# A four-layer graph network: the first layer's leaky ReLU moved from VectorE to ScalarE, and the order of all engines laid anew

**Profiler page.** How to read it: one execution, slowest core, us unless ns; L and a number is a source line. 1 busy time by engine, 2 the same in 40 slices (tenths; PEclk the granted TensorE clock), 3 DMA queues, 4 the chain that set the end, 5 groups by cost and what they waited for, 6 DMA issues and landing times.

```text
span 116.1 us, 2488 instructions; the slowest of 8 cores (115.0 to 116.1 us)
## 1 busy us (share of the span) xinstructions
PE 106.2 (91%) x956; PEld 97.5 (84%) x956; DVE 81.4 (70%) x240; ACT 63.0 (54%) x142; POOL 18.2 (16%) x34
## 2 busy tenths in 40 slices
PE   5989999999999999998999997799999999999920
PEld 5989999999999997987879685598999999999700
DVE  0152444797869657865979799999797755449991
ACT  2534343521773928654567694384559486976300
POOL 6000610000400300020220002220211300005370
PEclk9999999999999999999999999999999999999995
DMA  2999988700000000000000000000000000000405
GB/s 49 219 269 316 275 236 168 251 2 0 3 6 0 0 6 0 0 8 0 0 0 0 6 0 0 0 6 3 0 0 0 0 6 0 0 0 0 160 21 181
DMA packets 5462, 6.35 MB, mean 55 GB/s; under 512 B 838, under 2 KB 4166, under 8 KB 5452
## 3 DMA queue, kind: packets, MB, share of 16 engines
q1 hardware_dynamic: 5020, 5.68, 17.3%
q10 hardware_dynamic: 432, 0.53, 2.1%
HBM read 5.16 MB, written 1.05 MB: 54 GB/s over the span
## 4 chain that ended last, share of the span: by engine, by line
PE 69%; DVE 17%; ACT 4%; DMA 4%; POOL 2%; issue 1%; POOLq 0%; DVEq 0%
PE ps L357 9%; PE ps L358 9%; PE ps L359 9%; PE ps L387 6%; PE ps L523 4%; DMA w_raw<-in_wraw 4%; DVE st L1095 3%; PE ps L458 3%; PE ps L480 3%; PE ps L588 3%; PE ps L593 3%; PE ps L380 3%; PE ps L589 3%; DVE space L1117 3%; POOL rs L1434 2%; PE ps L641 2%
## 5 line engine op out<-in xcount | busy, mean ns | idle before, releaser
L1434 POOL TENSOR_TENSOR rs<-ve,neg_half 128x2 f32<-128x2 f32 (+1 forms) x20 | 14.0, 706 | 84.5 <-DVE ve L1110 84.5
L357 PE MATMUL ps<-w_hi,split 128*128 128x256 f32 (+2 forms) x64 | 20.4, 318 | 0.5 <-ACT w_hi L859 0.5
L358 PE MATMUL ps<-w_lo,split 128*128 128x256 f32 (+2 forms) x64 | 19.0, 297 | 0.0
L359 PE MATMUL ps<-w_hi,split 128*128 128x256 f32 (+2 forms) x64 | 18.9, 296 | 0.0
L1117 DVE TENSOR_SCALAR space<-space,mv,rs 128x256 f32<-128x256 f32 x32 | 11.9, 407 | 3.3 <-POOL rs L1434 3.0
L864 ACT ACTIVATE space<-ps 128x512 f32<-128x512 f32 x20 | 11.5, 597 | 4.5 <-PE ps L458 2.0
L357 PEld LDWEIGHTS ps<-w_hi,split 128*128 128x128 f32 x64 | 12.3, 192 | 1.0 <-ACT w_hi L859 0.8
L1095 DVE BATCH_NORM_STATS2 st<-space 128x6 f32<-128x256 f32 x32 | 12.3, 416 | 0.2
L358 PEld LDWEIGHTS ps<-w_lo,split 128*128 128x128 f32 x64 | 12.3, 191 | 0.2
L359 PEld LDWEIGHTS ps<-w_hi,split 128*128 128x128 f32 x64 | 12.2, 191 | 0.0
L1199 DVE TENSOR_TENSOR space<-ps,space 128x1024 f32<-128x1024 f32 x8 | 9.6, 1219 | 2.8 <-PE ps L523 2.8
(11 more groups left out here) (94 smaller groups left out, 232.8 us busy)
## 6 DMA issues: line engine op xcount, KB each, us to landing
w_raw<-in_wraw SPq DMA_DIRECT2D x5, 256.0 KB, 7.6
space<-in_x SPq DMA_DIRECT2D x4, 256.0 KB, 6.3
out<-space SPq DMA_DIRECT2D x8, 128.0 KB, 1.9
space<-in_xT SPq DMA_DIRECT2D x3, 256.0 KB, 7.0
space<-in_aT SPq DMA_DIRECT2D x4, 128.0 KB, 7.1
w_raw<-in_wraw SPq DMA_DIRECT2D x1, 384.0 KB, 7.2
wv_cols<-in_wvT ACTq DMA_DIRECT2D x1, 262.5 KB, 6.1
w_raw<-in_wraw ACTq DMA_DIRECT2D x2, 128.0 KB, 4.5
```

What stands on the lines that cost most here:

```text
L357: pe.matmul(dst, left[1], right[0], start=start, stop=False, skip_group_check=True)
L358: pe.matmul(dst, left[0], right[1], start=False, stop=False, skip_group_check=True)
L359: return pe.matmul(dst, left[0], right[0], start=False, stop=stop, skip_group_check=True)
L1434: pool.tensor_tensor(t.rs[n][:, part], t.ve[n][:, part], neg_half[:, part], ALU.pow)\
```

**Timings so far.**

- Time, median of 3: 118.75 us (118.31 to 120.99)
- The profiled execution's own time: 117.89 us
- Its span on the slowest core: 116.1 us
- TensorE busy: 106.2 us (91%)
- VectorE busy: 81.4 us (70%)
- ScalarE busy: 63.0 us (54%)
- GpSimd busy: 18.2 us (16%)
- Chain that ended last: TensorE 69%, VectorE 17%, ScalarE 4%, DMA 4%

**Computes.**

```python
def _L0_gnn_ref(X, A, Wv, bv, aw, ab, Wk, bk):
    Xw = X @ Wv + bv
    sj = Xw @ aw[:d, 0]
    si = Xw @ aw[d:, 0]
    e = jax.nn.leaky_relu(sj[:, None, :] + si[:, :, None] + ab[0], negative_slope=0.2)
    alpha_matrix = A * jnp.exp(e)
    transition = alpha_matrix / (jnp.sum(alpha_matrix, axis=-1, keepdims=True) + 1e-12)
    H = jnp.zeros(X.shape[:-1] + (d,), dtype=X.dtype)
    Xk = X
    for k in range(Wk.shape[0]):
        H = H + Xk @ Wk[k] + bk[k]
        Xk = jnp.einsum('bij,bjd->bid', transition, Xk)
    return jax.nn.relu(H)
...
x = _layernorm(x + _L0_gnn_ref(x, adj, ...))
x = _layernorm(x + _L1_gnn_ref(x, adj, ...))
x = _layernorm(x + _L2_gnn_ref(x, adj, ...))
x = _layernorm(x + _L3_gnn_ref(x, adj, ...))
```

**Patch.** The first layer's leaky ReLU leaves VectorE. Before, VectorE read the row term from the bank, added the constant and the column term (one pass over 128x256), and took the larger of the sum and 0.2 times it (a second pass). Now VectorE adds the constant to the column term alone (two columns, `sj`), and ScalarE reads the row term from the bank, adds `sj` as its per-partition bias and applies the Prelu, one instruction for each of the lane's two graphs. The buffer `zsum` is gone. Beside that, the sequences of TensorE, ScalarE and VectorE are laid anew over the whole kernel, and two steps of GpSimd change places. The work on TensorE is the same, in another order. Shown are the new functions and the stretches of the sequences around the first two layers; later stretches are permuted in the same way.

```diff
-        self.zsum = first.take(G, P)
...
+        self.sj = sb(f"sj{n}", [P, G])
...
 TensorE
             a_y2(l0, 0)
+            has_consts()
             a_y2(l0, 1)
             a_y2(l1, 0)
-            has_consts()
+            a_y2(l1, 1)
+            a_si(l0)
             a_xw1(l1, 0)
+            a_xw1(l1, 1)
             has_weights(2)
-            a_si(l0)
-            a_y2(l1, 1)
-            a_xw1(l1, 1)
             has_bias_rows()
+            a_rsum(l0)
+            a_si(l1)
             a_xw0(l0, 0)
-            a_rsum(l0)
+            a_xw0(l0, 1)
+            a_rt(l0)
             a_xw0(l1, 0)
-            a_rt(l0)
-            a_xw0(l0, 1)
-            a_si(l1)
...
             a_xht(l0, 0)
-            a_xht(l1, 0)
             a_xht(l0, 1)
-            a_xht(l1, 1)
-            a_x1t(l3)
+            a_xpt(l3)
+            has_weights(4)
             a_xh(l0)
             a_xp(l2)
-            a_xh(l1)
-            a_xpt(l3)
-            a_xct(l2)
             a_xp(l3)
             a_xct(l3)
+            has_weights(5)
+            a_scores(l2, l3, 0)
+            a_xht(l1, 0)
+            a_xht(l1, 1)
             b_x2t(l0)
-            a_scores(l2, l3, 0)
-            b_x2t(l1)
-            has_weights(4)
+            a_xh(l1)
+            a_scores(l2, l3, 1)
             b_qkv(l0, 0)
             b_qkv(l0, 1)
-            a_scores(l2, l3, 1)
-            c_ak(l0)
-            b_qkv(l1, 0)
-            c_wt(l0)
-            has_weights(6)
-            has_weights(5)
             a_xht(l2, 0)
             a_xht(l2, 1)
...
 ScalarE
+            def a_leaky(t):
+
+                act.wait_ge(si_mm, t.at(1))
+                act.wait_ge(sj_ready, t.at(1))
+                for b in range(G):
+                    op = act.activation(t.zrelu[:, b, :], t.side[:, 0, b * P:(b + 1) * P], ACT.Prelu,
+                                        bias=t.sj[:, b:b + 1], alpha=SLOPE)
+                op.then_inc(zrelu_ready, 1)
...
             a_y2(l0)
+            a_leaky(l0)
             xa_hi(l2)
             a_exp(l0)
             a_y2(l1)
+            a_leaky(l1)
             xa_hi(l3)
...
 VectorE
-            def a_z(t):
-
-                dve.wait_ge(si_mm, t.at(1))
+            def a_sj(t):
+
+                dve.wait_ge(y2_ready, t.at(1))
                 dve.wait_ge(z_const_ready, 1)
-                s_i = t.side[:, 0, 0:G * P].rearrange("p (b n) -> p b n", b=G)
-                dve.scalar_tensor_tensor(t.zsum, s_i, z_const[:, 0:1],
-                                         t.y2[:, :, D:D + 1].broadcast_to([P, G, P]),
-                                         ALU.add, ALU.add).then_inc(zsum_ready, 1)
-
-                dve.wait_ge(zsum_ready, t.at(1))
-                dve.scalar_tensor_tensor(t.zrelu, t.zsum, SLOPE, t.zsum, ALU.mult, ALU.max)\
-                   .then_inc(zrelu_ready, 1)
+                dve.tensor_scalar(t.sj[:], t.y2[:, :, D], z_const[:, 0:1], None, ALU.add).then_inc(sj_ready, 1)
...
             a_sum(1, l0)
-            a_sum(1, l1)
             norm_stats(1, l0)
             norm_aggr(1, l0)
+            lo_of_weights(5)
             norm_eps(1, l0)
+            norm_rows(1, l0)
+            a_scores(l2, 0)
+            a_scores(l3, 0)
+            b_x2_lo(l0)
+            a_sum(1, l1)
+            a_scores(l2, 1)
             norm_stats(1, l1)
             norm_aggr(1, l1)
+            lo_of_weights(6)
             norm_eps(1, l1)
```

More of the change, by code:

```diff
@@ L228, in build @@
         si_mm = sem("si_mm")
-        zsum_ready = sem("zsum_ready")
+        sj_ready = sem("sj_ready")
         zrelu_ready = sem("zrelu_ready")
@@ L704, in _ @@
             a_ty2(l0)
+            has_c()
             a_rsum(l1)
-            a_si(l2)
             a_xw0(l1, 1)
@@ L709, in _ @@
             a_tz(l0)
-            has_c()
+            a_si(l2)
+            a_xw1(l2, 0)
             a_ty2(l1)
             a_y2(l3, 0)
+            a_y2(l3, 1)
             a_rsum(l2)
             a_tz(l1)
+            a_si(l3)
+            a_xw1(l3, 0)
             a_rt(l2)
-            a_xw1(l2, 0)
-            a_y2(l3, 1)
             has_weights(3)
+            a_x1t(l0)
             a_xw1(l2, 1)
+            a_xw0(l2, 0)
             a_ty2(l2)
-            a_si(l3)
-            a_xw0(l2, 0)
-            a_x1t(l0)
+            a_xw1(l3, 1)
             a_xw0(l2, 1)
+            a_rsum(l3)
             a_x1t(l1)
@@ L731, in _ @@
             a_xp(l1)
+            a_rt(l3)
             a_xct(l1)
-            a_rsum(l3)
+            a_ty2(l3)
+            a_scores(l0, l1, 0)
             a_x1t(l2)
[L735 to L740, removed]
             a_xw0(l3, 0)
@@ L743, in _ @@
             a_tz(l3)
+            a_scores(l0, l1, 1)
             a_xpt(l2)
+            a_x1t(l3)
+            a_xct(l2)
             a_xht(l0, 0)
-            a_xht(l1, 0)
             a_xht(l0, 1)
-            a_xht(l1, 1)
-            a_x1t(l3)
+            a_xpt(l3)
+            has_weights(4)
             a_xh(l0)
             a_xp(l2)
-            a_xh(l1)
-            a_xpt(l3)
-            a_xct(l2)
             a_xp(l3)
             a_xct(l3)
+            has_weights(5)
+            a_scores(l2, l3, 0)
+            a_xht(l1, 0)
+            a_xht(l1, 1)
             b_x2t(l0)
-            a_scores(l2, l3, 0)
-            b_x2t(l1)
-            has_weights(4)
+            a_xh(l1)
+            a_scores(l2, l3, 1)
             b_qkv(l0, 0)
             b_qkv(l0, 1)
-            a_scores(l2, l3, 1)
-            c_ak(l0)
-            b_qkv(l1, 0)
-            c_wt(l0)
-            has_weights(6)
-            has_weights(5)
             a_xht(l2, 0)
             a_xht(l2, 1)
-            b_qkv(l1, 1)
+            c_ak(l0)
             a_xh(l2)
+            b_x2t(l1)
+            c_wt(l0)
             a_xht(l3, 0)
             a_xht(l3, 1)
+            b_qkv(l1, 0)
+            has_weights(6)
+            b_qkv(l1, 1)
             a_xh(l3)
             c_ak(l1)
+            b_x2t(l2)
+            c_wt(l1)
             c_ax(l0)
-            c_wt(l1)
-            b_x2t(l2)
-            c_h1(l0)
             b_qkv(l2, 0)
             b_qkv(l2, 1)
+            c_h1(l0)
+            c_ak(l2)
             b_x2t(l3)
-            c_ak(l2)
+            c_wt(l2)
             c_s2(l0)
-            c_wt(l2)
+            b_qkv(l3, 0)
             c_s2_lo(l0)
-            b_qkv(l3, 0)
             b_qkv(l3, 1)
+            c_h2(l0)
+            c_ak(l3)
             c_ax(l1)
-            c_ak(l3)
-            c_h2(l0)
+            has_weights(7)
             c_wt(l3)
+            c_s3(l0, 0)
+            c_ax(l2)
+            c_s3(l0, 1)
             c_h1(l1)
-            c_ax(l2)
+            c_s3_lo(l0, 0)
+            c_h1(l2)
+            c_s3_lo(l0, 1)
             c_s2(l1)
[L797 to L800, removed]
+            c_out(l0, 0)
             c_s2_lo(l1)
@@ L803, in _ @@
             c_s2(l2)
-            c_s3_lo(l0, 0)
             c_h2(l1)
-            c_s3_lo(l0, 1)
-            c_out(l0, 0)
+            c_h1(l3)
             c_s2_lo(l2)
-            c_h1(l3)
+            c_out(l0, 1)
+            c_s3(l1, 0)
+            c_s2(l3)
+            c_s3_lo(l1, 0)
             c_h2(l2)
+            c_s2_lo(l3)
             c_s3(l1, 1)
[L812 to L815, removed]
             c_s3_lo(l1, 1)
-            c_out(l0, 1)
             c_out(l1, 0)
+            c_h2(l3)
             c_out(l1, 1)
-            c_h2(l3)
             c_s3(l2, 0)
+            c_s3(l2, 1)
             c_s3_lo(l2, 0)
-            c_s3(l2, 1)
             c_s3_lo(l2, 1)
+            c_s3(l3, 0)
             c_out(l2, 0)
-            c_s3(l3, 0)
             c_out(l2, 1)
@@ L966, in _ @@
             xa_hi(l0, [0])
+            split_weights(0, 1)
             xa_hi(l0, [1])
-            split_weights(0, 1)
             split_weights(1, 0)
             split_weights(1, 1)
+            split_weights(1, 2)
             xa_hi(l1)
-            split_weights(1, 2)
             split_weights(2)
             a_y2(l0)
+            a_leaky(l0)
             xa_hi(l2)
@@ L977, in _ @@
             a_y2(l1)
+            a_leaky(l1)
             xa_hi(l3)
+            a_exp(l1)
+            a_zed(l0)
+            a_y2(l2)
             split_weights(3)
-            a_exp(l1)
-            a_y2(l2)
-            a_zed(l0)
+            a_leaky(l2)
             a_exp(l2)
+            split_weights(4)
             a_zed(l1)
             a_y2(l3)
-            split_weights(5)
-            split_weights(4)
+            a_x1_hi(l0)
+            a_leaky(l3)
+            a_exp(l3)
             a_zed(l2)
             split_weights(6)
-            a_exp(l3)
-            a_x1_hi(l0)
             a_x1_hi(l1)
@@ L995, in _ @@
             a_xp(l0)
+            a_xp(l1)
             a_xct(l0)
-            a_xp(l1)
             a_xct(l1)
+            a_zed(l3)
             a_x1_hi(l2)
             a_tanh(l0, 0)
-            a_zed(l3)
             a_tanh(l1, 0)
+            a_xpt(l2)
             a_tanh(l0, 1)
```

(156 more changed lines are left out.)

**Outcome.** The kernel now needs 1.1% more time.

The changed kernel takes 119.96 us (median of 4 runs, 119.77 to 123.75), the kernel before 119.44 us (118.31 to 120.99) over the 4 runs taken by then. The ratio is 1.0111, with a 95% interval of 1.0056 to 1.0166: slower by about 1.1%. It is taken over the fast executions alone, so it is not the ratio of the two medians. The profiled execution took 119.77 us; its slowest core spans 118.0 us, against 116.1 us before, and the median core 117.2 against 115.65 us.

What follows compares the result with a forecast made beforehand. The prediction took TensorE as the limit from 10 us to the end of the last stage, with VectorE carrying the waits between 70 and 80 us; 118.75 us less 0.8 us from the new sequence gave 117.9 us, range 116.0 to 120.4 us.

Steps and rivals of the forecast that it cites:

- the removal itself brings nearly nothing: First layer, by about 32 us: 3.0 us less VectorE work, 2.8 us more on ScalarE, nearly no gain in time.
- no table load was added: First layer on ScalarE: the Prelu should need no table of its own; otherwise each load would cost 1.28 us.
- the new order fills a third of the 2.2 us which TensorE waits between 60 and 80 us: Between 60 and 80 us: the new sequence fills at best 2.2 us of TensorE waiting; a third counted, 0.8 us off.
- the worst case: New sequence, no place given: at worst it opens new waits; no size given in that sentence.
- TensorE never waits early: Up to about 32 us: TensorE is the limit from 10 us, busy all 10.00 us between 20 and 30 us.
- The way to the slower side that I named: Sixth weight section, asked for before lanes 2 and 3's scores: TensorE waits some 2.5 us for its low part, end 121.3 us.

**Why the prediction was wrong.**

**The forecast was 117.9 us, 0.8 us faster; the kernel became 1.1% slower.** The measured 119.96 us lies inside the range, but that is the range's width and not the account behind it: the direction does not hold.

**That the removal itself brings nearly nothing: right.** The step counted 3.0 us less on VectorE and 2.8 us more on ScalarE, both by 32 us, where TensorE never waits. With the Prelu put into the old order and nothing else changed, the ratio is 0.9998 (0.9986 to 1.0010), VectorE is busy 2.6 us less, ScalarE 2.4 us more, and no table load was added. This holds for the old order. In the new one, where TensorE does wait for the first layer, the kernel with the two VectorE passes put back was 1.0 us longer from first to last product.

**That the new order fills a third of the 2.2 us which TensorE waits between 60 and 80 us, with nothing set against it for new waits: this step failed.** New waits were named as the worst case, and none was counted in the sum. In that stretch the new order even filled half: TensorE's idle time went from 2.19 to 1.11 us. But ahead of it the order opened 0.74 us of waiting at 17 us and 1.30 us between 49 and 60 us. The sentence that TensorE never waits early was true of the old order only, and I carried it over to an order that I had not read against it.

**What the main cause is.** In the new order TensorE asks at three steps for rows that the other engines have not finished. With the old order and the Prelu the time stands at 0.9998 of the kernel before, with the whole change at 1.0111. In the trace, on every core from the first product of weight section 1 to the last output products, the kernel before takes 97.5 us, the Prelu in the old order 97.7 us, the changed kernel 99.1 us. Cut into three parts that hold the same products of TensorE in either order, the last two differ so:

- **First part, up to lane 2's second-layer projection: 0.6 us longer** (38.75 against 38.13 us). The new order asks for lane 0's row sums before ScalarE's exponential and VectorE's mask are through, and waits 0.74 us. With the row sums set one product later and nothing else changed this part took 37.75 us, 1.0 us less, and the parts behind it stayed as they were. So this wait is shown to be 1.0 us of the loss in the trace; without it the new order would be 0.4 us ahead here.
- **Middle, from there to lane 1's product of the adjacency with its keys: 1.4 us longer** (23.39 against 21.99 us). TensorE waits 1.08 us for lane 3's normed rows, where the kernel before waited 0.36 us: they come at 52.5 us in one as in the other, but the head products of lanes 0 and 1, 1.96 us of work that stood ahead, now stand behind. And it waits 0.89 instead of 0.1 us for the scores of lanes 2 and 3, as the turn of lane 0's rows no longer stands between them and the product whose copy they need.
- **Last part: 0.65 us shorter** (36.94 against 37.60 us). This is the gain that was forecast, near the 0.8 us that were counted.

How the 1.4 us of the middle divide is not settled: TensorE's idle time there grew by 0.9 us, and the rest is not explained. No run took the loss out. With the old order kept up to 52 us, and so with the head products ahead of lane 3's rows, the wait for these fell to 0.37 us, but the middle took 24.19 us, since a wait of 1.40 us opened at the second scores of lanes 2 and 3. On top of that the turns of lanes 0 and 1 were put back to their old place alone, then with lane 1's norm, and in a third run lane 0's third layer: none was shorter than the 99.25 us from first to last product that they started from (99.3, 100.1 and over 105 us), and all ran into longer waits. The order of one engine is fitted to that of the others, and a part of the old one put into the new does not bring its time along.

**The way to the slower side that I named** was that TensorE asks early for weight section 5 and waits some 2.5 us for its low part, to 121.3 us. TensorE did wait there, for 0.9 us, but not for the weights: with the row sums set later and section 5 also split earlier on ScalarE, the wait stayed at 0.9 us and the time from first to last product at the 98.1 us of the row sums alone. It waited for the copy of lane 3's rows.

**What stays open besides.** With the row sums set later the trace is 1.0 us shorter on every core, but the kernel took 119.83 us, a ratio of 1.0175 (1.0124 to 1.0225) to the 118.01 us of the kernel before beside it; one core's products began at 13.4 us in the execution traced. In the five profiled kernels with the new start 5 of 40 cores began behind 12.4 us, in the six with the old start 1 of 48. The new start has ScalarE wait for a second weight load before it copies the second half of an input that may be there already; whether that is why was not tried.

**What to carry to other kernels.**

Where one engine is busy without a break, work taken from its helpers is worth nothing as long as that engine's order stays; where the change also permutes the sequences, the forecast has to be made for the permutation, step by step along the first lane, and not for the operation. An idle stretch that a new order fills is no gain until one has looked for what it opens ahead of it. Cut the span at a few steps that all variants share, and start at the first that the loads no longer move: here that gave times within 0.15 us on all cores, where the whole time moved by more than the effect. Choose the cuts so that the same work lies ahead of each, as a step that itself changed its place makes one part look longer and the other shorter: here 40 products crossed the scores of lanes 2 and 3.

**What the runs showed of the hardware.**

**A wait can cost the clock, on some cores of the same run.** In the kernel with the turns of lanes 0 and 1 early, TensorE stood still for 1.88 us on all eight cores; between 61 and 63 us it did 0.25 us of work on one core and 0.26 us on another. The first then showed a granted clock of 0.50 between 65 and 67 us (of the two levels the lower, 1.2 GHz), the second 1.00. The five cores that fell took 100.5 to 100.6 us from first to last product, the three others 99.3 us, so it cost 1.3 us. The Trainium skill, "TensorE: Matmul & The Clock Gate", Part 1: The HAM clock gate, says that the throttled state is the default and that activity releases it; the trace agrees with the fall behind a pause (0.50), and shows that a pause of the same length need not bring it.

**VectorE and GpSimd were both slower side by side.** In the changed kernel VectorE's low part of section 2 (L1092) on core 1 runs beside GpSimd's subtraction of the biases (L1450), and on core 0 it is over before that begins. Timeline of core 1, then of core 0:

```profile
12.92 1.60 POOL L1450 TENSOR_TENSOR bias_rows<-bias_raw,bias_rows 32x512 fp32r<-32x512 f32 x1
...
13.30 1.77 DVE L1092 TENSOR_TENSOR w_lo<-w_raw,w_hi 128x512 fp32r<-128x512 f32 x1
```

```profile
12.43 0.69 DVE L1092 TENSOR_TENSOR w_lo<-w_raw,w_hi 128x512 fp32r<-128x512 f32 x1
...
13.68 1.28 POOL L1450 TENSOR_TENSOR bias_rows<-bias_raw,bias_rows 32x512 fp32r<-32x512 f32 x1
```

The same subtraction takes 1.77 us instead of 0.69 us, GpSimd's 1.60 instead of 1.28 us. The other cores of this execution agree: where the two overlap (two more cores) GpSimd's took 1.60 us and VectorE's 0.84 and 1.10 us, on the rest 1.28 us and 0.68 to 0.69 us. These 1.08 us are most of the gap between the 1.3 us that VectorE is busy less on the slowest core and the 3.0 us that had been counted; with the Prelu alone in the old order, where the two do not overlap on the slowest core, VectorE was busy 2.6 us less. No run moved the subtraction alone; the cause is read from the cores.
